# Taking two score tiles per row-maximum instruction, splitting q and mixing the channel inputs on GpSimd, and visiting V once per key tile

## What was changed

Five things change. (1) Rope and flat maxima: TensorE fills two adjacent banks (two query tiles of one head) and one VectorE instruction reduces both; a pair starts at an even place of the ring, and a place that is skipped for this has no reader of its own. (2) The split of q moves from VectorE to GpSimd. (3) The channel mixing: the inputs are mixed by five GpSimd operations instead of by doubled weights and doubled matmuls; four preparing operations on VectorE go. (4) In bits runs V is visited once per key tile. (5) On TensorE the scores of a tick come before the ring's entries, on VectorE the sides before the maxima, on ScalarE the copy of the maxima rows after the exponential. The side stages get more steps (rope 15 to 17, bits 19 to 22, flat 11 to 13, alibi 12 to 13, ffn 6 to 12), and many evictions are placed 0.2 of a step sooner.

```diff
 def setup:
-    for n in ("wr_cur", "wr_prev", "wk_cur", "wk_prev"):
-        w[n] = sb(n, [P, D])
+    load("w_r", [P, D], d.W_rT)
+    load("w_k", [P, D], d.W_kT)
+    load("mu_r", [P, 1], col(d.mu_r))
+    load("mu_k", [P, 1], col(d.mu_k))
...
-                v.tensor_scalar(w.wr_cur[:], w_r[:], mu_r[:, 0:1], None, ALU.mult)
-                v.tensor_scalar(w.wk_cur[:], w_k[:], mu_k[:, 0:1], None, ALU.mult)
-                v.tensor_scalar(w.wr_prev[:], w_r[:], om[:, 0:1], None, ALU.mult)
-                v.tensor_scalar(w.wk_prev[:], w_k[:], om[:, 1:2], None, ALU.mult)
...
+    def visit(G):
+        return 1 if kind_of(G) == "bits" else PV_KT
+    pv_at = {16 * G + 4 * (kt + visit(G) - 1) + PV_LAG: (G, kt) for G in range(NG) for kt in range(0, TT, visit(G))}
...
+    def take(entry):
+        two = entry[0] == "max" and not causal(kind_of(entry[1]))
+        if two:
+            taken[0] += taken[0] % 2
+        ring_no[entry] = taken[0]
+        taken[0] += 2 if two else 1
...
 TensorE:
+                def free(r):
+                    before = r - RB
+                    while before >= 0 and read_of[before] is None:
+                        before -= RB
+                    if before >= 0:
+                        pe.wait_ge(*read_of[before])
...
-                    nc.tensor.matmul(ps_c[:], w.wk_cur[:], cur, start=True, stop=False)
-                    nc.tensor.matmul(ps_c[:], w.wk_prev[:], xnT[:, 0:T], start=False, stop=True
-                                     ).then_inc(c.ffn_ps, 1)
...
+                    for t in range(TT):
+                        last = nc.tensor.matmul(ps_c[:, P * t:P * t + P], mid[:, P * t:P * t + P], w.w_r[:],
+                                                start=True, stop=True)
...
+                    nc.tensor.matmul(ps_c[:], w.w_k[:], act_b[:], start=True, stop=True).then_inc(c.ffn_ps, 1)
...
+                    if not masked:
+                        r, j = ring_no["max", G, k], heads[0]
+                        free(r + 1)
+                        for i in range(2):
+                            last = tile_product(ps_max[:, r % RB + i, :], q_ring, G, j, qt + i, SCORE_ROWS,
+                                                along(k_ring, G, j, SCORE_ROWS, 0, T))
+                        last.then_inc(ring_full, 1)
+                        return
...
                 for tick in range(ticks):
                     t = tick - LAG
+                    if 0 <= t < 16 * NG:
+                        scores(t // 16, t % 16)
                     for what, G, k in ring_at.get(tick, ()):
...
-                    if 0 <= t < 16 * NG:
-                        scores(t // 16, t % 16)
                     if t in pv_at:
...
 GpSimd:
+                def split_q(s, a, at):
+                    yield at
+                    n = no.qk[s, a]
+                    pool.wait_ge(*qk32_ready(s, a, 1))
...
+                    split(qk32[1][:], rest[1][:], parts[1], c.q_split, 3 * n, c.q_parts)
...
                 def ffn(s, f):
+                    g_.tensor_tensor(act_a[:], cur, prev, ALU.subtract).then_inc(c.mixed, 1)
...
+                    g_.tensor_tensor(mid[:], act_a[:], w.mu_r[:, 0:1].to_broadcast([P, T]), ALU.mult).then_inc(c.mixed, 1)
...
+                    g_.tensor_tensor(mid[:], mid[:], prev, ALU.add).then_inc(c.mixed, 1)
...
+                    g_.tensor_tensor(act_b[:], act_a[:], w.mu_k[:, 0:1].to_broadcast([P, T]), ALU.mult).then_inc(c.mixed, 1)
...
+                    g_.tensor_tensor(act_b[:], act_b[:], prev, ALU.add).then_inc(c.mixed, 1)
...
 VectorE:
+                    if not causal(kind_of(G)):
+                        v.tensor_reduce(neg_max[:, n % 2, qt:qt + 2, heads[0]], ps_max[:, r % RB:r % RB + 2, :],
+                                        AX.X, ALU.max, negate=True).then_inc(ring_read, 1)
+                        return
...
+                    side.upto(tick)
                     G = tick // 16 - 1
...
                         outputs(*out_at[t])
-                    side.upto(tick)
```

More of the change, by code:

```diff
@@ L442, in setup @@
         tmp.clear()
-STEPS = {"load": 3, "ln": XN_AT + 4, "rope": 15, "bits": 19, "flat": 11, "alibi": 12, "post": 2, "post_flat": 8,
-         "ffn": 6, "store": 1, "moe": 14, "prep": 6, "fetch": 1, "gate": 22, "expert": 17}
+STEPS = {"load": 3, "ln": XN_AT + 4, "rope": 17, "bits": 22, "flat": 13, "alibi": 13, "post": 2, "post_flat": 8,
+         "ffn": 12, "store": 1, "moe": 14, "prep": 6, "fetch": 1, "gate": 22, "expert": 17}
 MAX_PACE = 1.25
 BANKS = {"ln": (XN_AT + 2,), "rope": (0, 1.5, 3, 4.5, 6), "bits": (0, 1.5, 3, 4.5, 7), "flat": (0, 1.5, 3),
-         "alibi": (0, 1.5, 3), "post": (0,), "post_flat": (2, 4), "ffn": (0, 1.5, 4), "moe": (0, 7, 9),
+         "alibi": (0, 1.5, 3), "post": (0,), "post_flat": (2, 4), "ffn": (4.4, 6.6, 10), "moe": (0, 7, 9),
          "prep": (1.5,), "gate": (8, 10, 20), "expert": (0, 1.5, 12.5, 14.5)}
@@ L519, in max_tiles, with max_entries @@
         return [(qt, [j], T) for j in range(GH) for qt in range(TT)]
+    def max_entries(G):
+        n = len(max_tiles(G))
+        return range(n) if causal(kind_of(G)) else range(0, n, 2)
     ring_at = {}
@@ L570, in chain_end @@
         return int(first + pace * chain_steps(n)) + 1
-    count = {}
+    count, stored_before = {}, {}
     no = Views(ln={}, norm={}, qk={}, qk_mats={}, rope={}, bits={}, flat={}, post={}, upd={}, ffn={}, moe={})
@@ L589, in layers @@
                 number("ffn", (s, i))
+                stored_before[s, i] = count.get("moe", 0)
                 number("upd", (s, 2 * i + 1))
@@ L627, in chain @@
                 yield at
-                ring_no[name, s, i, k] = len(ring_no)
+                take((name, s, i, k))
         return chain
@@ L634, in layers @@
         for entry in ring_at.get(tick, ()):
-            ring_no[entry] = len(ring_no)
+            take(entry)
         banks.upto(tick)
@@ L765, in layers @@
         o_ready = sem("o_ready")
-        read_of, reads = [None] * len(ring_no), {"row": 0, "other": 0}
+        read_of, reads = [None] * taken[0], {"row": 0, "other": 0}
         for entry, r in ring_no.items():
@@ L773, in layers @@
                 read_of[r] = (row_read if who == "row" else ring_read, reads[who])
+                if entry[0] == "max" and not causal(kind_of(entry[1])):
+                    read_of[r + 1] = read_of[r]
         full_of = {}
@@ L870, in rope_ @@
                 def rope_(s, a):
-                    yield from write_parts(s, a, (11, 13))
+                    yield from write_parts(s, a, (9, 14))
                 def plain(s, a):
-                    yield from write_parts(s, a, (8, 10) if kinds[a] == "alibi" else (8, 9))
+                    yield from write_parts(s, a, (8, 12))
                 def bits_(s, a):
-                    yield from write_parts(s, a, (8, 9))
+                    yield from write_parts(s, a, (8, 12))
                     n = no.bits[s]
-                    yield 17
+                    yield 20
                     sp.wait_ge(c.hk_parts, n + 1)
                     sp.dma_start(d.hk_scratch[n].rearrange("i c t -> c i t"), hk_parts).then_inc(c.hk_out, 16)
-                    yield 18
+                    yield 20.5
                     sp.wait_ge(c.u_parts, n + 1)
@@ L1102, in ffn @@
                     n = no.ffn[s, f]
[L1103 to L1110 removed]
+                    yield 4.4
+                    pe.wait_ge(c.mixed, 5 * n + 3)
+                    ps_c = claim(("ffn", s, f, 0), c.tanh_r, n + 1)
                     for t in range(TT):
[L1112 to L1114 removed]
+                        last = nc.tensor.matmul(ps_c[:, P * t:P * t + P], mid[:, P * t:P * t + P], w.w_r[:],
+                                                start=True, stop=True)
                     last.then_inc(c.ffn_ps, 1)
[L1116 removed]
+                    yield 6.6
+                    pe.wait_ge(c.mixed, 5 * n + 5)
+                    ps_c = claim(("ffn", s, f, 1), c.relu, n + 1)
+                    nc.tensor.matmul(ps_c[:], w.w_k[:], act_b[:], start=True, stop=True).then_inc(c.ffn_ps, 1)
+                    yield 10
                     pe.wait_ge(c.k_act, n + 1)
@@ L1284, in times_v @@
                             pe.wait_ge(o_read, G)
-                    for k in range(kt, kt + PV_KT):
+                    for k in range(kt, kt + visit(G)):
                         q0 = P * k if causal(kind) else 0
@@ L1343, in plain @@
                     for which in range(2):
-                        yield 1.5 * which + 1
+                        yield 1.5 * which + 0.8
                         act.wait_ge(c.qk_ps, no.qk_mats[s, a] + which + 1)
@@ L1466, in _ @@
                     side.upto(tick)
+                    for what, G, k in ring_at.get(tick, ()):
+                        if what == "row":
+                            take_max_rows(G)
                 side.upto(ALL_TICKS)
@@ L1509, in split_k @@
                     split(qk32[0][:], rest[0][:], parts[0], c.k_split, 3 * n, c.k_parts)
```

(43 more changed lines are left out.)

76 lines of the change are left out of this document (33 added, 43 removed).

## The program it belongs to

```python
x = x + attn_a(ln(x))    # "rope": rotary, no mask, softmax over all 512 keys
x = x + ffn(ln(x))       # the channel mixing below
x = x + attn_b(ln(x))    # "bits": causal, tanh of the scores plus a bias of bits
x = x + ffn(ln(x))
x = x + attn_c(ln(x))    # "flat": no mask, heads cut from the flat array
x = x + moe(ln(x))
x = x + attn_d(ln(x))    # "alibi": causal, a slope per head
x = x + moe(ln(x))

def ffn(x):
    x_prev = shift_by_one_token(x)
    xr = mu_r * x + (1.0 - mu_r) * x_prev
    xk = mu_k * x + (1.0 - mu_k) * x_prev
    r = sigmoid(xr @ W_r)
    k_act = square(relu(xk @ W_k))
    return r * (k_act @ W_v)
```

## The kernel as it stood

| | |
|---|---|
| median of the timed runs | 2242.65 us |
| the profiled execution, its own time | 2236.99 us |
| its span in the trace | 2235.2 us |
| TensorE matmuls busy | 1868.8 us, 84% |
| VectorE busy | 1701.8 us, 76% |
| ScalarE busy | 1272.1 us, 57% |
| GpSimd busy | 409.7 us, 18% |
| chain that ended last | PE 45%, DVE 30%, issue 9%, ACT 6%, DMA 4%, POOL 3% |
| granted TensorE clock, mean | 0.923 |

### Profiler output for the unedited kernel

How to read it: one execution, slowest core, us unless ns; L and a number is a source line. 1 busy time by engine, 2 the same in 40 slices (tenths; PEclk the granted TensorE clock), 3 DMA queues, 4 the chain that set the end, 5 groups by cost and what they waited for, 6 DMA issues and landing times.

```text
span 2235.2 us, 44908 instructions
## 1 busy us (share of the span) xinstructions
PE 1868.8 (84%) x16093; PEld 828.4 (37%) x16093; DVE 1701.8 (76%) x4085; ACT 1272.1 (57%) x2893; POOL 409.7 (18%) x520
## 2 busy tenths in 40 slices
PE   1699898888898889888888888898889889888874
PEld 0133333344343223232333444333334445555542
DVE  6798886777788888877767778887877658787752
ACT  0255567788565555545558888565555436554440
POOL 4111112211111111121322211111111221122212
PEclk9699999899899999999999999999999889998985
DMA  1321233343112121212123332121212212322100
GB/s 54 91 70 42 58 89 102 91 109 84 41 41 62 59 69 50 69 47 54 48 74 103 101 94 75 48 59 58 62 54 80 72 45 80 91 85 61 56 23 12
DMA packets 126630, 148.81 MB, mean 67 GB/s; under 512 B 42487, under 2 KB 103074, under 8 KB 126406
## 3 DMA queue, kind: packets, MB, share of 16 engines
q1 hardware_dynamic: 123360, 142.99, 22.1%
q0 software_dynamic: 1344, 2.08, 0.5%
q10 hardware_dynamic: 1704, 0.87, 0.2%
HBM read 101.65 MB, written 43.71 MB: 65 GB/s over the span
## 4 chain that ended last, share of the span: by engine, by line
PE 45%; DVE 30%; issue 9%; ACT 6%; DMA 4%; POOL 3%; SPq 1%; POOLq 0%; ACTq 0%; DVEq 0%
PE n_ps_o L1288 13%; DVE n_neg_max L1951 13%; PE n_ps_st L810 5%; PE n_ps_max L810 5%; PE n_ps_max L1030 3%; PE n_ps_max L807 3%; ACT n_probs L1431 3%; DVE n_probs L1974 2%; DVE n_o_t L1986 2%; PE n_ps_max L1245 2%; DVE n_stats L1619 2%; PE n_ps_st L807 2%; ACT n_probs L1446 1%; PE n_ps_max L1020 1%; PE n_ps_max L1084 1%
## 5 line engine op out<-in xcount | busy, mean ns | idle before, releaser
L1431 ACT ACTIVATE n_probs<-n_ps_st 128x512 f32<-128x512 f32 (+3 forms) x2048 | 1009.0, 525 | 791.9 <-PE n_ps_st L810 334.0
L1951 DVE TENSOR_REDUCE n_neg_max<-n_ps_max 128x1 f32<-128x512 f32 x1376 | 887.0, 667 | 277.6 <-PE n_ps_max L810 100.4
L810 PE MATMUL n_ps_st<-w_q_ring,w_k_ring 98*128 98x512 bf16 (+7 forms) x1536 | 502.5, 337 | 17.2 <-ACT n_probs L1431 14.1
L1288 PE MATMUL n_ps_o<-n_probs,w_vx 128*9 128x512 f32 (+3 forms) x4096 | 450.4, 561 | 0.4 <-ACT n_probs L1431 0.4
L810 PE MATMUL n_ps_max<-w_k_ring,w_q_ring 96*128 96x512 bf16 (+3 forms) x1024 | 347.1, 357 | 56.1 <-DVE n_neg_max L1951 23.3
L1974 DVE SCALAR_TENSOR_TENSOR n_probs<-n_probs,w_alpha,n_ps_max 128x256 f32<-128x256 f32 (+3 forms) x512 | 263.2, 535 | 100.2 <-PE n_ps_max L1247 69.1
L1446 ACT ACTIVATE n_probs<-n_probs 128x256 f32<-128x256 f32 (+3 forms) x512 | 255.0, 502 | 1.4 <-DVE n_probs L1974 1.1
L807 PE MATMUL n_ps_max<-w_k_ring,w_q_ring 96*32 96x512 bf16 x2048 | 218.8, 403 | 25.4 <-DVE n_neg_max L1951 12.5
L807 PE MATMUL n_ps_st<-w_q_ring,w_k_ring 98*32 98x512 bf16 x2048 | 214.4, 398 | 1.1 <-ACT n_probs L1446 1.1
L810 PEld LDWEIGHTS n_ps_st<-w_q_ring,w_k_ring 98*128 98x128 bf16 (+1 forms) x1536 | 154.1, 101 | 155.8 <-ACT n_probs L1431 63.8
L810 PEld LDWEIGHTS n_ps_max<-w_k_ring,w_q_ring 96*128 96x128 bf16 x1024 | 102.2, 100 | 258.1 <-DVE n_neg_max L1951 98.3
(11 more groups left out here) (290 smaller groups left out, 2156.8 us busy)
## 6 DMA issues: line engine op xcount, KB each, us to landing
w_q_ring<-q_scratch SPq DMA_DIRECT2D x384, 96.0 KB
w_k_ring<-k_scratch SPq DMA_DIRECT2D x96, 288.0 KB
n_hq_ring<-u_scratch SPq DMA_DIRECT2D x96, 156.0 KB
k_scratch<-n_k_parts SPq DMA_DIRECT2D x32, 384.0 KB, 3.7
q_scratch<-n_q_parts SPq DMA_DIRECT2D x32, 384.0 KB, 2.6
w_k_ring<-k_scratch SPq DMA_DIRECT2D x96, 96.0 KB
u_scratch<-n_k_parts SPq DMA_DIRECT2D x8, 288.0 KB
u_scratch<-n_k_parts SPq DMA_DIRECT2D x24, 96.0 KB
```

Source lines behind the costliest of these rows:

```text
L810: return nc.tensor.matmul(out, stack[:, j, P * t:P * t + P], moving, start=True, stop=stop)
L1288: last = nc.tensor.matmul(ps_o[32 * j:32 * j + HD + 1, q0:T], vx[:, r % V_RING, k, GH * g + j, :], probs[(16 * G + GH * k + j) % P_RING][: ...
L1431: return nc.scalar.activation(probs[e % P_RING][:, 0:n], ps_st[:, e % SB, 0:n], function)
L1951: v.tensor_reduce(neg_max[:, n % 2, qt, heads[0]:heads[-1] + 1], ps_max[:, r % RB, 0:keys * len(heads)].rearrange("p (j k) -> p j k", k=keys),
```

## Forecast, written ahead of the run

The prediction took TensorE and VectorE to pace each other over four banks in rope and flat runs. About 85 us gained, less 50 for the ring and a few for GpSimd, was put at 40 us: 2,200 us, range 2,130 to 2,262.

## Timing with the edit

The kernel now needs 2.8% less time.

The changed kernel takes 2177.56 us (median of four runs, 2168.61 to 2180.50) against 2242.31 us (four runs). The ratio is 0.9715, 95% interval 0.967 to 0.976: 64 us or 2.9% faster.

The account below looks back on a forecast made before the run.

Parts of the forecast that it names:

- the mixing: TensorE sheds second-half mixing matmuls, 24.7 and 17.7 us, 42 us in all, about 25 counted; VectorE's setup loses about 4 us.
- 85 us gained: Half of 90 us in rope and flat, a quarter of the rest, about 25 of TensorE's 42, 4 of setup.
- a few more for GpSimd: A few us lost to GpSimd's latency at the start and under the sides; about 180 us of work added there.
- split of q on GpSimd: VectorE sheds four operations in each of 32 runs, estimated at 80 us, the subtraction alone 24.7 us.
- The saving of the pair: On VectorE, a 1,024-column reduction takes about 1,250 ns instead of 1,360; over 512 pairs 55 us go.
- The cost of the coarser ring: Two pairs fill the ring; side banks force skipped places: perhaps 0.3 us, some ten times in 16 runs, about 50 us.
- Work taken off VectorE: Pairs and split of q together shed 135 us, two thirds in rope and flat runs; should count there, though not fully.
- strongest way to the other side: TensorE loses its lead over VectorE: 0.7 us serial fill after each of 160 side banks, 110 us, ending near 2,265 us.

## Afterwards

### Why the prediction had the right side, by other terms than its own

The prediction was 2,200 us, 2,130 to 2,262 us, faster with a chance of 0.68. Measured were 2,178 us. Side and size were right, but of the terms only the mixing was. Its own terms also don't add up to its number: 85 us gained, 50 us lost in the ring and a few more for GpSimd leave some 30 us, and it wrote 40. In the table each measured term is a difference of ratios times 2,242 us, with one part of the change undone at a time:

| part | predicted | measured |
|---|---|---|
| pairs: one reduction over two banks of the ring of four | 27 us gained on VectorE, 50 us lost in the ring: 23 us lost | 82 us lost |
| split of q on GpSimd | 29 us gained | none that can be measured |
| mixing on GpSimd, setup | 25 and 4 us gained | 33 us gained |
| V visited once per key tile in bits | not in the sum | 40 us gained |
| order of a tick | not in the sum | 79 us gained |

Each measured term is uncertain by some 12 us. (The order was undone on the kernel without pairs, the others on the changed one.) Their sum, 70 us, stands beside 64 us measured for the whole. The longer side stages and the earlier evictions were not undone; the sum leaves no need for them, but can't rule out some 30 us either way.

The three terms that the prediction priced come to 49 us lost: with them alone the kernel would have taken about 2,290 us, an estimate, and been slower. That it came out faster, near the number given, is luck: two parts that were not priced outweighed the one that went wrong.

- **The main cause of the gain** is the order of work, in two parts. With the old order of a tick on all three engines (on TensorE the row-maxima tiles ahead of the scores) the kernel without pairs takes 2,166 us instead of 2,092, and ScalarE's exponentials wait 54 us longer for scores. With V visited for two key tiles in the bits runs the changed kernel takes 2,214 us instead of 2,178. These two, 79 and 40 us, and the 33 us of the mixing, less the 82 us that the pairs cost, make 70 us, beside the 64 measured. The diff showed both parts; the prediction named neither. It said that the bits and alibi runs "keep their ring as it was" and looked no further, yet 53 of the 60 us that the span lost fell in the bits stages: 256.7 to 221.8 us and 244.9 to 226.7 us. Of the order's gain 54 us lie in the rope and flat stages, where the 74 us of the pairs ate them up: those stages together went from 1,206 to 1,214 us. That the order works by handing out scores before TensorE stands at a full ring fits the waits; it was not shown apart from the orders of VectorE and ScalarE.
- **The saving of the pair was too large.** The prediction took 680 ns for a reduction of 512 columns, 108 ns of it fixed, and saved that once per pair: 55 us for 512 pairs, half of it counted. The instruction was well met (1,219 ns for 1,250 estimated), but reductions in a row overlap. In the chains of waits from the start to 120 us before and to 130 us after:

```profile
77.93 2.97 DVE n_neg_max L1951 x5
```

```profile
79.77 2.24 DVE n_neg_max L1992 x2
```

  Five single ones take 2.97 us, 594 ns each; two double ones 2.24 us, 1,120 ns each. So about 68 ns are saved per pair where VectorE is busy, and over the whole kernel its busy time is 24 us lower with pairs than without (1613.9 and 1638.3 us), not 55. The Trainium skill, "VectorE: DVE Perf Modes", section "The TRN2 errata", puts a PSUM-to-SBUF operation at 120 cycles plus one per column at 0.96 GHz, which is an estimate of 658 ns for 512 and 1,192 ns for 1,024 columns. The trace agrees for the length of one instruction, 680 and 1,219 ns. It is the overlap in a row that changes the sum.
- **The cost of the coarser ring was too small.** This is the step that failed: the prediction charged the ring for its skipped places alone, "0.3 us, some ten times in each of 16 runs", 50 us. For those it was not far off: 179 places cost 34 us, 0.19 us each. Two things were not in the sum. A bank is held until the whole 1,024 columns are reduced, and VectorE can't begin before both tiles are there: 25 us, after what the instruction saves (one reduction against two on the same ring). And two maxima tiles in a row delay what stands behind them: 23 us (both tiles of a pair at one tick, without skipped places, against one tile at a time). So the pairs cost 82 us and not 23. The prediction did name the mechanism as its strongest way to the other side, TensorE losing its lead, with 110 us; it is what happened, and was outweighed.
- **Work taken off VectorE was overrated.** With the split of q back on VectorE, 61 us more busy time there, the kernel took 2,177.4 us, as against 2,177.6 with it on GpSimd. VectorE was busy 74% of the span, and in the changed kernel it waits for TensorE in rope (24.0 us in 120 to 280 us) more than TensorE's weight loads wait for it (15.4 us). GpSimd takes 1,162 ns for the subtraction that took VectorE 772 ns, but that did not lengthen the start: q's parts leave for DRAM at 59.12 us before and at 59.24 us after.
- **The mixing** was right in size: 25 us and 4 us of setup predicted, 33 us measured with doubled weights and matmuls put back. The setup itself gave little: TensorE's wait for it went from 26.1 to 25.1 us.

### What to carry to other kernels

Look at what stands in a row ahead of the instruction that feeds another engine. In the bits stage the longest wait for a score tile (3.9 us) pointed at it, while the share of busy time did not; visiting V in halves added no matmul and gave 40 us.

A larger instruction over a small ring is paid for in lead. With four banks, pairs leave two slots, and every odd guest takes one of them. Price the turn-taking as well as the instruction's fixed cost, and take that fixed cost from instructions in a row.

A change of many parts that comes out 3% faster can hide a part that loses 4%: undo the parts one by one. And before a few us in one stage are explained, compare two kernels whose code is the same there: here such a stage differed by 8 us.

### What the runs showed of the hardware

- A reduction of 512 columns from PSUM lasts 680 ns, but in a row of five the next starts after 594 ns; one of 1,024 columns over two adjacent banks lasts 1,219 ns, and in a row of two takes 1,120 ns. So no extra cost of an instruction over two banks is seen.
- A V visit of two key tiles (16 rows of fp32 matmuls) took 3.00 us at 442 us in a bits run of before, where the granted clock was 0.50; the same work as two single visits took 1.04 and 0.83 us in the changed kernel at a granted clock of 1.00.
- In the two bits stages the granted clock was 0.89 and 0.94 before, 0.98 and 0.98 in the changed kernel, and 0.93 and 0.92 with the double visits put back. The Trainium skill, "TensorE: Matmul & The Clock Gate", section "The HAM clock gate", has the clock set by how busy the engine has been recently. No run here isolates what it did before each fall: over the first bits stage TensorE was busy 222.6 of 256.7 us before and 195.3 of 221.8 us after, 0.87 and 0.88, which neither bears that out nor contradicts it.
- GpSimd does an elementwise fp32 subtraction of 128x512 in 1,162 ns, VectorE in 772 ns, a ratio of 1.5.
